# Edge rows placed in two generations of source buckets instead of one

### Which function is being tuned?

```python
def _L3_gnn_ref(x, edge_index, edge_attr, u, batch, W1, b1, W2, b2, W3, b3):
    ...
    seg = edge_index[0]
    sums = jax.ops.segment_sum(edge_attr, seg, num_segments=n)
    cnt = jax.ops.segment_sum(jnp.ones((edge_attr.shape[0],), edge_attr.dtype), seg, num_segments=n)
    v_e = sums / jnp.maximum(cnt, 1.0)[:, None]
    comb = jnp.concatenate([x, v_e, u[batch]], axis=1)
    h = jax.nn.relu(comb @ W1 + b1)
    h = jax.nn.relu(h @ W2 + b2)
    return h @ W3 + b3
...
    x = x + _L0_gnn_ref(...)   # relational messages, 16 relations
    x = x + _L1_gnn_ref(...)   # two sums over edges
    x = x + _L2_gnn_ref(...)   # four sums over edges, with matmuls between
    x = x + _L3_gnn_ref(h, edge_index, edge_attr_48, ...)
```

### What does the change do?

A bucket becomes two: one of 30 x 128 rows for the edges of the first 42 blocks, and one of 6 x 128 rows for those of the other 7 and the rest. After block 42 the running count of each bucket is set back to zero and kept aside. The last part sums all 49 first-generation buckets, with no MLP between them, then all 49 of the second generation, adds the two and runs the MLP. The first loads wait only for the blocks of the first generation. 120 split steps are spread over the aggregations and the last 18 over the first-generation sums. The one-hot tiles of the first generation are made on VectorE by one instruction for each of 21 tiles, with the key as a scalar operand, and those of the second by one wide instruction.

```diff
-CAPC = 35
-CAP = CAPC * P
+GENS = 2
+CAPC = (30, 6)
+CAP = [c * P for c in CAPC]
+FIRST = 42
...
-DVE_HOTS = 26
+ACT_HOTS = 9
+AGG_STEPS = 120
...
-        def step_piece(step):
-
-            return step * (2 * NH * 6) // split_steps
+        def step_slot(step):
+
+            if step < AGG_STEPS:
+                return step * (2 * NH * 6) // AGG_STEPS
+            return 2 * NH * 6 + (step - AGG_STEPS) * NBK // (split_steps - AGG_STEPS)
...
-                for q in range(3):
-                    sp.wait_ge(s(f"l3_moved{q}"), 16 * SB_K * (len(range(q, NSB + 1 - EARLY, 3)) + (q < EARLY)))
-                for n in range(NBK):
-                    if n >= 3:
-                        sp.wait_ge(s("node_mm"), n)
-                    at = FRONT + n * CAP
-                    sp.dma_start(sorted_in[n % 3], l3_sorted[at:at + CAP, :].rearrange("(p k) w -> p k w", k=CAPC)).then_inc(s(f"sorted_in{n % 3}"), 16)
+                for gen in range(GENS):
+                    blocks = (FIRST, NSB + 1)[gen] - EARLY
+                    for q in range(3):
+                        sp.wait_ge(s(f"l3_moved{q}"), 16 * SB_K * (len(range(q, blocks, 3)) + (q < EARLY)))
+                    for t in range(NBK):
+                        n = gen * NBK + t
+                        if n >= 3:
+                            sp.wait_ge(s("node_mm"), n)
+                        at = FRONT + gen * NBK * CAP[0] + t * CAP[gen]
+                        sp.dma_start(sorted_in[n % 3][:, 0:CAPC[gen], :],
+                                     l3_sorted[at:at + CAP[gen], :].rearrange("(p k) w -> p k w", k=CAPC[gen])).then_inc(s(f"sorted_in{n % 3}"), 16)
...
-                    v.tensor_copy(l3_held[:], held_out).then_inc(s("held_ready"), 1)
+                    if j < 3:
+                        v.tensor_copy(l3_held[:], held_out).then_inc(s("held_ready"), 1)
+                    else:
+                        v.tensor_scalar(l3_held[:], held_out, stay[:, bass.ds(n, 1)], None, ALU.mult).then_inc(s("held_ready"), 1)
+                        link(v.scalar_tensor_tensor(l3_first[:], held_out, leave[:, bass.ds(n, 1)], l3_first[:], ALU.mult, ALU.add))
+                        v.sem_inc(s("held_ready"), 1)
...
-                def node_hots(t, slot, trip, q):
-
-                    v.wait_ge(s(f"sorted_in{slot}"), trip * 16 + 16)
-                    v.wait_ge(s("node_mm"), t + 1)
-                    if t >= 2:
-                        v.wait_ge(s("act_hot"), t - 1)
-                    v.tensor_copy(node_keys[q][:], sorted_in[slot][:, DVE_HOTS:CAPC, KEY:WL].rearrange("p k a -> p (k a)")).then_inc(s("node_key"), 1)
-                    v.tensor_tensor(node_hot[q][:, 0:DVE_HOTS, :], io256[:, 0:P].unsqueeze(1).to_broadcast([P, DVE_HOTS, P]),
-                                    sorted_in[slot][:, 0:DVE_HOTS, KEY:WL].to_broadcast([P, DVE_HOTS, P]), ALU.is_equal).then_inc(s("node_hot"), 1)
+                def node_hots(gen, n):
+
+                    slot, q, keys = n % 3, n % 2, sorted_in[n % 3][:, 0:CAPC[gen], KEY:WL]
+                    v.wait_ge(s(f"sorted_in{slot}"), n // 3 * 16 + 16)
+                    v.wait_ge(s("node_mm"), n + 1)
+                    if gen == 0:
+                        if n >= 2:
+                            v.wait_ge(s("act_hot"), n - 1)
+                        v.tensor_copy(node_keys[q][:], keys.rearrange("p k a -> p (k a)")).then_inc(s("node_key"), 1)
+                        v.wait_ge(s("node_key"), n + 1)
+                        for k in range(CAPC[0] - ACT_HOTS):
+                            ins = v.tensor_scalar(node_hot[q][:, k, :], io256[:, 0:P], node_keys[q][:, k:k + 1], None, ALU.is_equal)
+                        ins.then_inc(s("node_hot"), 1)
+                    else:
+                        v.tensor_tensor(node_hot[q][:, 0:CAPC[1], :], io256[:, 0:P].unsqueeze(1).to_broadcast([P, CAPC[1], P]),
+                                        keys.to_broadcast([P, CAPC[1], P]), ALU.is_equal).then_inc(s("node_hot"), 1)
...
                 for t in range(NBK):
-                    node_hots(t, t % 3, t // 3, t % 2)
+                    node_hots(0, t)
                     if t:
-                        node_out(t - 1, (t - 1) % 3)
+                        node_out(0, t - 1)
+                    split_step(2 * NH * 6 + t)
+                for t in range(NBK):
+                    n = NBK + t
+                    node_hots(1, n)
+                    node_out(1 if t else 0, n - 1)
```

More of the change, by code:

```diff
@@ L65 @@
 ZERO_W = 848
-ZERO_DMAS = -(-NBK * CAPC * WL // (2 * ZERO_W))
-assert SB_REST * SB_K == E - NSB * SB and NSB == NG // TG and NSB % 3 == 0 and CAP < FRONT
+ZERO_DMAS = -(-NBK * sum(CAPC) * WL // (2 * ZERO_W))
+assert SB_REST * SB_K == E - NSB * SB and NSB == NG // TG and NSB % 3 == 0 and CAP[0] < FRONT and EARLY < FIRST < NSB
 assert PIECES == AHEAD_Z + 4 * (NG // TG) and FULL - PIECES * 8 == 2
@@ L238, in build @@
         split_steps = 3 * (NSB - EARLY - 1)
-        def step_piece(step):
-            return step * (2 * NH * 6) // split_steps
-        step_at = {step_piece(step): step for step in range(split_steps)}
-        assert split_steps < 2 * NH * 6
+        def step_slot(step):
+            if step < AGG_STEPS:
+                return step * (2 * NH * 6) // AGG_STEPS
+            return 2 * NH * 6 + (step - AGG_STEPS) * NBK // (split_steps - AGG_STEPS)
+        step_at = {step_slot(step): step for step in range(split_steps)}
+        assert AGG_STEPS % 3 == 0 and len(step_at) == split_steps and FIRST <= AGG_STEPS // 3 + EARLY
         n_cols = (NSB + 1) * SB_K
@@ L301, in build @@
         a_half = [t.bitcast(f8).rearrange("p (g f) -> p g f", g=HG) for t in half_words]
-        SORTED_W = CAPC * WL // 2
+        SORTED_W = CAPC[0] * WL // 2
         sorted_in = [t.bitcast(bf16).rearrange("p (k w) -> p k w", w=WL)
                      for t in (ld_all[:, 0:SORTED_W], ld_all[:, SORTED_W:2 * SORTED_W], rel_and_z[:, 0:SORTED_W])]
-        node_hot = [hid_T[:, q * CAPC * P // 2:(q + 1) * CAPC * P // 2].bitcast(bf16).rearrange("p (k f) -> p k f", f=P) for q in range(2)]
-        node_keys = [sb(f"node_key{q}", [P, CAPC - DVE_HOTS]) for q in range(2)]
+        node_hot = [hid_T[:, q * CAPC[0] * P // 2:(q + 1) * CAPC[0] * P // 2].bitcast(bf16).rearrange("p (k f) -> p k f", f=P) for q in range(2)]
+        node_keys = [sb(f"node_key{q}", [P, CAPC[0]]) for q in range(2)]
+        later_sum = [hid_T[:, CAPC[0] * P + q * D48:CAPC[0] * P + (q + 1) * D48] for q in range(2)]
         top2 = work[:, 0:2 * D].rearrange("p (m d) -> p m d", d=D)
@@ L597, in _ @@
             with sp.Else():
+                sp.wait_ge(s("late"), LATE["sums_wanted"])
                 load_sums(7)
@@ L860, in split_low, with split_step @@
                                   A["edge_attr_48"][block * SB:block * SB + parts * SB_K, :].rearrange("(p k) d -> p k d", k=SB_K)).then_inc(s(f"l3_in{n % 3}"), 16)
+            def split_step(slot, parts):
+                blk, part = divmod(step_at.get(slot, -1), 3)
+                if slot in step_at and part in parts:
+                    if part == 0:
+                        split_middle(blk + 2)
+                    elif part == 1:
+                        split_low(blk + 2)
+                    elif blk + 2 < NSB - EARLY:
+                        split_high(blk + 3)
             with act.If(flag2):
@@ L878, in agg @@
                         m = 2 * NH * a + i
[L879 to L884, removed]
+                        split_step(m, (0, 1))
                         if i % 2:
                             out(m // 2, i // 2 % 2, i // 2 * (HG // TG), min(HG // TG, SRC_T - i // 2 * (HG // TG)))
-                        if m in step_at and part == 2 and blk < NSB - EARLY:
-                            split_high(blk + 1)
+                        split_step(m, (2,))
                 with act.Else():
@@ L954, in _ @@
                 for t in range(NBK):
+                    first = CAPC[0] - ACT_HOTS
+                    hots = node_hot[t % 2][:, first:CAPC[0], :]
+                    act.wait_ge(s("node_key"), t + 1)
+                    act.wait_ge(s("node_mm"), t + 1)
+                    act.sem_inc(s("turn"), 1)
+                    for k in range(ACT_HOTS):
+                        ins = act.activation(hots[:, k, :], io256[:, 0:P], ACT.Abs, bias=node_keys[t % 2][:, first + k:first + k + 1], scale=-1.0)
+                    ch.link(ins)
+                    act.activation(hots, hots, ACT.Relu, bias=ones[:, 0:1], scale=-1.0).then_inc(s("act_hot"), 1)
+                    split_step(2 * NH * 6 + t, (0, 1, 2))
+                act.wait_ge(s("node_hot"), NBK + 1)
+                for t in range(NBK):
                     if t % BT == 3 and t > BT:
@@ L1003, in _ @@
             v.memset(l3_held[:], 0)
+            v.memset(l3_first[:], 0)
+            v.memset(stay[:], 1.0)
+            v.memset(leave[:], 0)
+            link(v.memset(eps[:], EPS))
+            v.memset(stay[:, FIRST - 1:FIRST], 0)
```

(58 more changed lines are left out.)

58 lines of the change are left out of this document (24 added, 34 removed).

### What did one profiled run look like?

How to read it: one execution, slowest core, us unless ns; L and a number is a source line. 1 busy time by engine, 2 the same in 40 slices (tenths; PEclk the granted TensorE clock), 3 DMA queues, 4 the chain that set the end, 5 groups by cost and what they waited for, 6 DMA issues and landing times.

```text
span 6104.5 us, 83728 instructions
## 1 busy us (share of the span) xinstructions
PE 3504.6 (57%) x18191; PEld 1755.8 (29%) x18192; DVE 2563.8 (42%) x7891; ACT 1503.7 (25%) x3741; POOL 3187.4 (52%) x3191
## 2 busy tenths in 40 slices
PE   5377777777777777776324544345365345455347
PEld 2133333333333333333101222112132112222136
DVE  6266666666666666666330020131120021120368
ACT  3133333323323232322211111111111112111158
POOL 2455555555555555555376555645625635626720
PEclk8588888878888887888656676667666667667679
DMA  5333333333333333333123444334324334324256
GB/s 181 93 77 81 81 78 78 77 80 77 77 77 80 77 77 78 80 77 71 38 93 135 145 146 131 119 112 145 107 79 144 111 132 146 108 79 156 79 200 237
DMA packets 593641, 646.86 MB, mean 106 GB/s; under 512 B 423668, under 2 KB 430418, under 8 KB 587261
## 3 DMA queue, kind: packets, MB, share of 16 engines
q1 hardware_dynamic: 374705, 459.40, 23.2%
q0 software_dynamic: 101760, 110.75, 9.2%
q10 hardware_dynamic: 117068, 75.50, 4.1%
HBM read 451.74 MB, written 190.23 MB: 105 GB/s over the span
## 4 chain that ended last, share of the span: by engine, by line
PE 35%; issue 21%; another core or an unknown queue 21%; DVE 10%; DMA 8%; ACT 2%; POOL 2%; DVEq 1%; SPq 0%; ACTq 0%; POOLq 0%
PE bank L1742 10%; PE bank L1743 7%; PE bank L1823 6%; PE bank L1747 6%; DMA ld_all<-adjacency 3%; DMA rel_table<-ld_all 2%; DMA rel_and_z<-adjacency 1%; DVE hid_T L1305 1%; DMA ld_all<-l_sorted 1%; POOL l_sorted L711 1%; DVE hid_T L1326 1%; DVE hid_T L1584 1%; PE bank L1939 1%; PE bank L1771 1%
## 5 line engine op out<-in xcount | busy, mean ns | idle before, releaser
L711 POOL DMA_INDIRECT l_sorted<-arena,l_pos x1504 | 1539.2, 1023 | 1339.3 <-ACT arena L854 877.4
L686 POOL DMA_INDIRECT ld_all<-rel_table,rel_and_z x1564 | 1545.8, 988 | 1133.0 <-remote 503.2
L1742 PE MATMUL bank<-hid_T 128*128 128x400 f16 x2346 | 965.7, 412 | 672.6 <-issue 539.8
L1743 PE MATMUL bank<-hid_T 128*128 128x384 f16 x2346 | 940.5, 401 | 44.3 <-issue 43.5
L1326 DVE TENSOR_SCALAR hid_T<-count_key,hid_T 128x400 f16<-128x400 int16 x2346 | 592.1, 322 | 754.5 <-remote 526.7
L1823 PE MATMUL bank<-rel_and_z,ld_all 128*128 128x512 fp8e4 (+1 forms) x1872 | 522.3, 414 | 602.9 <-issue 534.1
L1823 PE MATMUL bank<-ld_all 128*128 128x512 fp8e4 (+1 forms) x1950 | 511.4, 420 | 337.4 <-issue 138.4
L1747 PE MATMUL bank<-ld_all,arena 128*32 x4692 | 527.1, 250 | 123.3 <-issue 121.3
L1742 PEld LDWEIGHTS bank<-hid_T 128*128 x2346 | 255.9, 109 | 1157.3 <-issue 1153.9
L774 ACT CAST ld_all<-bank 128x400 fp8e4<-128x400 f32 x391 | 191.1, 489 | 1551.6 <-remote 999.7
L1266 DVE COPY accT<-bank 128x512 f32<-128x512 f32 (+1 forms) x78 | 51.1, 656 | 1215.4 <-remote 797.1
(11 more groups left out here) (289 smaller groups left out, 4103.0 us busy)
## 6 DMA issues: line engine op xcount, KB each, us to landing
ld_all<-adjacency SPq DMA_DIRECT2D x72, 1600.0 KB
rel_and_z<-adjacency SPq DMA_DIRECT2D x72, 1600.0 KB
l_sorted<-zeros SPq DMA_DIRECT2D x147, 424.0 KB
arena<-in_edge_attr SPq DMA_DIRECT2D x195, 256.0 KB
ld_all<-l_sorted SPq DMA_DIRECT2D x33, 1277.5 KB, 6.0
adjacency<-ld_all ACTq DMA_DIRECT2D x391, 100.0 KB
rel_table<-ld_all SPq DMA_DIRECT2D x49, 520.0 KB, 3.6
ld_all<-rel_table,rel_and_z POOLq DMA_INDIRECT x1564
```

Source lines behind the costliest of these rows:

```text
L686: pool.indirect_dma_start(ring[:, c % RING, 0:TW], None, rel_table, bass.IndirectOffsetOnAxis(ap=rel_i[:, c:c + 1], axis=0)).then_inc(s(f" ...
L711: pool.indirect_dma_start(l3_sorted, bass.IndirectOffsetOnAxis(ap=l3_pos[0:parts, n * SB_K + k:n * SB_K + k + 1], axis=0), rows16[q][0:par ...
L1742: pe.matmul(b0[:, 0:w0], low[:, 0:P], pair_hot[q % 2][:, k, 0:w0], start=k == 0, stop=k == CG - 1)
L1743: pe.matmul(b1[:, 0:GW - w0], low[:, P:2 * P], pair_hot[q % 2][:, k, 0:GW - w0], start=k == 0, stop=k == CG - 1)
```

### How fast was the old version?

| | |
|---|---|
| Time, median of 3 runs | 4679.84 us (4676.11 to 4682.98) |
| Span of the profiled execution | 6104.5 us |
| PE busy | 3504.6 us (57%) |
| VectorE busy | 2563.8 us (42%) |
| ScalarE busy | 1503.7 us (25%) |
| GpSimd busy | 3187.4 us (52%) |
| Chain that ended last | PE 35%, issue 21%, another core or an unknown queue 21%, DVE 10%, DMA 8% |

### What did the forecast say?

GpSimd's scatters were taken to bound the middle: 1,925 + 157 us instead of 1,925 + 259, about 100 us less, with 10 to 20 us taken back, gives 4,590 us, range 4,510 to 4,690.

### Faster or slower?

Faster: a run takes 1.6% less time than it did.

The kernel after takes 4608.62 us (median of 4 runs, 4605.18 to 4610.07), the one before on the same chip 4681.41 us (4 runs). The ratio is 0.9844, 95% interval 0.983 to 0.9858: 73 us, or 1.6%, faster, and the interval leaves out 1. The forecast was 4,590 us.

The account below looks back on a forecast made before the run.

Parts of the forecast that it names:

- GpSimd bounds the middle: Between layer 0 and the last part: GpSimd's scatters, 1,925 us, hold back the six aggregations, estimated at 1,450 us.
- The estimate for the aggregations: Six aggregations beside the scatters: 78 cycles of 12.3 us, 960 us; with finalizing, layer norms and dense parts 1,450 us.
- 1,925 us for all 1,504 scatters: GpSimd between layer 0 and the last part: 47 blocks of 32 scatters at 1.28 us each, unchanged by the change.
- First-generation sums of 245 us beside the scatters, then 157 us: Last part: first sums 5 us each, ending near 1,885 us; second generation 2.8 us each, 137 us, plus 20 to drain.
- the gain of the tail: After the last scatter: 157 us instead of 259 us, about 100 us less.
- 10 to 20 us taken back: Extra instructions in the ranking and imperfect overlap with GpSimd cost 10 to 20 us of the gain.
- The one-hot form: First-generation sums: no term of its own; thirty tiles, fewer on VectorE, and split steps give about 5 us a bucket.
- The rival: Scatters take 0.97 us unprofiled, aggregations bound the middle, two generations (245 + 157 us) only add: 4,760 us; slower 0.16.

### Why was the prediction right?

The main cause of the gain is that the stage ahead of the last part is bound by GpSimd's scatters, and the change lets the greater part of the sums run beside the last of them: what follows the last scatter shrinks from 266.5 to 111.8 us, while the way to the last scatter grows by 77 us. With this overlap alone taken away, and the two generations kept, the kernel took 4812.39 us. The measured time is 4608.62 us against 4681.41 us, ratio 0.9844.

**GpSimd bounds the middle.** The prediction took this from the pitch of 1.28 us between scatters, against an estimate of 1,450 us for the six aggregations. It was right. With half of the scatters left out the kernel before took 4,209 us instead of 4,688, and GpSimd's share of the chain of waits fell from 30% to 1%. The estimate for the aggregations was somewhat low: with GpSimd out of the way their matmuls took 1,506 us (1,858 with it), and the stretch from the first to the last scatter 1,626 us.

**1,925 us for all 1,504 scatters.** Too low. From first to last they took 2,087 us before the change and 2,133 us after. The base pitch of 1.28 us held (0.97 us and a gap of 0.30 us); three things were missed in both kernels. Some 40 scatters took 2 to 5 us instead of 0.97 us, 120 us more in all before the change and 109 us after; they stand beside VectorE's long elementwise operations on SBUF (in the kernel after, 4.26 us from 4148.14 us beside one of 3.63 us with two inputs). The last block's 32 scatters, of 106 rows, took 1.55 us each, and on 128 partitions 0.97 us, which made the kernel 16 us faster. And GpSimd waited 27 us before and 87 us after the change for split rows.

**First-generation sums of 245 us beside the scatters, then 157 us.** The first lasted 274 us (4193.7 to 4467.7 us), 5.6 us a bucket where the prediction had 5; as they still ended 29 us before the last scatter, where it had 40, that error cost nothing. The second, with the MLP, took 107 us after the last rows had landed, 2.2 us a bucket or less and not 2.8. The last part before was put at 259 us and measured 262 us in the second profile. These sizes make the gain of the tail 155 us where the prediction had 102.

**10 to 20 us taken back.** This is the mis-sized term: 77 us were taken back. 31 us are in the front, where the first scatters begin 25 us sooner without the new instruction that keeps the first generation's count and the wait behind it. 46 us are among the scatters, where GpSimd waits 60 us longer for split rows: 38 us of it at the two dense parts and 21 us at the last two blocks, while held scatters take 11 us less. With two blocks' split steps moved behind the dense parts the kernel after took 4,569 us, 39 us less; but the same move made the kernel before 25 us faster, so only 14 us of the 46 are shown to be the spacing's share of the cost, and why the waits at the dense parts grew stays open. The two errors, a gain 53 us too small in the tail and a loss 57 to 67 us too small ahead of it, nearly cancel. That the total came within 19 us is in this sense luck: the mechanism was right, its two sizes were not.

**The one-hot form.** The prediction put the first sums' overlap with GpSimd down as nearly free and gave the new form no weight of its own. It decides the sign. With the former wide instruction in the first generation the kernel took 4,702 us, slower than the kernel before (ratio 1.003), because scatters stand still while VectorE runs the form with two inputs from SBUF: 1.73 us a scatter instead of 0.97. 21 narrow instructions with two inputs gave the same 4,700 us, so it is the form and not the length of the instruction (a one-input reduce of 3.62 us held no scatter); and the new form alone, put into the kernel before where nothing runs beside it, made that kernel slower (4,695 us, ratio 1.0026). The Trainium skill says in GPSIMD Engine Reference, Key points, that GpSimd shares its SBUF interfaces with VectorE, with contention where a VectorE instruction is in a 2-port mode or has two SBUF inputs. By that rule both the wide and the narrow two-input form should contend, and these runs agree, with 109 and 110 us of held scatters more. Which instructions are in a 2-port mode no run here shows.

**The rival.** The prediction's other side was that the aggregations bound the stage, so that two generations only add work, with 4,760 us. It did not come to pass. What it feared, the price of the second generation, is real: with the overlap taken away the kernel took 4,812 us, 125 us more than before.

### What carries over to other kernels?

When one engine issues all the way through a stage and the stage behind it waits for its last item, split the data so that most of the later stage needs only most of the items; here that was worth about 200 us, against 125 us that the split itself cost. Before that is done, look at the instructions which will now run beside the busy engine: with VectorE instructions of two SBUF inputs in the overlap the gain was gone. And count the waits of the bounding engine afterwards: closing its idle gaps, dropping a wait in the loop that precedes it and filling up a partition count of 106 to 128 gave another 107 us on top of the 73 us of the change (4,501.85 us, ratio 0.9611).

### What did the runs show of the hardware?

- In these kernels a scatter of 128 rows from GpSimd takes 0.97 us and the next begins 0.30 us later. A scatter of 106 rows takes 1.55 us. The view of the DMA queues counts 101,760 packets for GpSimd's queue with 106 rows and 100,224 with 128, so the rows are cut up differently; how was not tried.
- VectorE instructions with two SBUF inputs hold up a scatter that begins while they run, until some 0.85 us after their end, and a back-to-back row of short ones holds it up like one long one (3.54 us beside 21 in 4.33 us; one begun 0.27 us into such a row took 1.06 us). The split's subtractions, of which one input is in PSUM, did not: scatters beside them took 0.97 us. A one-input reduce of 3,328 columns of f32, 3.62 us long, did not either (0.97 us beside it). But two scatters of the kernel after were held through a one-input elementwise instruction of 3,328 columns of f32 as well (4.56 us from 4156.35 us and 5.28 us from 4184.31 us, each across the end of a two-input and all of a one-input instruction); the one-input instructions of 128 columns of f16 held none (1.02 us at most among the scatters from 4299 to 4315 us), and what separates the two wasn't tried.
- The first profile of the kernel before was 1,425 us longer than its timed runs and gave GpSimd next to no share of the chain of waits. The second had the length of the timed runs and gave it 30%.
